# A renumbered order of work in five instruction streams of a fused transformer kernel

## The chip, the cores and the metric

The kernel runs on the 8 cores of one Trainium2 chip as one program. Each core computes one of the 8 sequences of the batch, alone. The metric is the device time of the slowest core in microseconds (us).

A core has five engines with an instruction stream each: TensorE (PE; its weight loads are listed apart as PEld), VectorE (DVE), ScalarE (ACT), GpSimd (POOL), and SyncE (SP), which here only issues DMAs. An engine takes its instructions strictly in the order in which they are written. Between engines only semaphores speak: an instruction that waits holds all that are behind it on its engine.

## The reference

One sequence of 512 tokens with 128 features goes through four residual steps:

```python
x = x + attention0(layernorm(x))   # 16 heads of 8, each token sees the last 128 keys; a latent branch:
                                   # 32 features attend to 64 pooled tokens; a sigmoid gate mixes the two
x = x + moe(layernorm(x))          # 8 experts of width 352, silu(gate) * up, top 2 of 8
x = x + ssm(layernorm(x))          # 64 states with a Cayley eigenvalue, as a causal convolution; + D * u
for l in range(2):                 # token shift, 8 heads of 64 in windows of 64, l2norm and rotary,
    x = x + attention(shift(x)) @ wo
    h = layernorm(shift(x)) * g + b
    a, g2 = split(h @ w1 + b1)     # 2 x 341 columns
    x = x + (a * gelu(g2)) @ w2 + b2
```

The real code forms the spectrum of the SSM by FFTs; the kernel does the same sum by turning factors and a triangular matrix.

## The kernel before

The 512 tokens are four tiles of 128. The first attention works through 32 pairs of heads (`PAIR_AT`: `scores0`, `local_max`, `local_exp`) and 16 quads (`QUAD_AT`: turning the weights by `turned0`, `weights_of_block`, `values0`). The latent branch (`POOLED_AT`) is one chain: queries (PE L1073), latent scores (L1079), `pooled_shift` on DVE (L1404 twice, L1409, L1410), the exponential on ACT (L758), eight transposes on PE (L1086), values, norm, output projection.

From there on the tokens go in two halves, h = 0 and 1. The experts run through 24 chunks for each half (`CHUNK_AT`): gate and up matmuls (L1021, L1022), silu in parts on ACT, DVE (L1517) and POOL (L587), the down projection (L1034), and after every third chunk DVE adds the weighted expert to x (L1529, two instructions). The down projections of one expert use one of two banks in turn, so the first of expert e waits until expert e - 2 has been added (`m_added`).

The two window layers l = 0, 1 with two halves h give four parts j = 2l + h. Each part has the same steps, j by j:

- two transposes of y (L1265), the V projection (L1273, twice), and four projections of queries and keys (units u = 0 to 3, L1285), with ACT squares (L797) behind them;
- `parts` on DVE for each u: the two rotary products (L1695, L1701) and the sum of squares (L1705), for u of 2 and 3 with the steps of the inverse norm of half the heads in between (L1668 to L1679); POOL adds the two products (`rotated`, L616), DVE multiplies by the inverse norm (`normed`, L1716), PE turns them (L1295), ACT copies them (L814);
- for the windows i = 0 to 3: scores (L1170), maximum (L1731), exponential (L825), POOL multiplies by the inverse sum (`weights`, L623), PE turns (L1181), ACT copies (L834), PE multiplies by the values (L1203), DVE copies out (L1746);
- output projection (L1216), y_mid (L1760), the shifted rows on PE (L1222, L1225), moments `f_mom` and layernorm on DVE, W1 (L1239, L1244), gelu (L853), `mlp` (L1782), W2 (L1252), and the addition of y (L1788).

Part j needs y of part j - 2 (parts 0 and 1: the output of the SSM of half 0 or 1). Part 1 therefore doesn't need W2 of part 0.

What orders the work: each engine's program is one function `step(s)`, called for every s from `FIRST_STEP` to `END_STEP`, and it writes a block of instructions when a number of a table plus the block's lag equals s:

```python
        def placed(s, at, lag):
            return [i for i, step in enumerate(at) if step + lag == s]
        def once(s, at, lag):
            return range(at + lag == s)
```

These numbers are used at build time alone. On the chip they wait for nothing: only their order within each engine is left of them. Blocks with the same s stand in the order of the code. The `START_AT` group is the first layernorm and its transposes, `COLUMN_AT` the eight column blocks of queries and keys, `TAIL_AT` the gate, the output projection and the second layernorm of each half, `SSM_AT`, `UNIT_AT`, `WINDOW_AT` and `FF_AT` the rear.

## Time and profile before

| | us |
|---|---|
| time, median of 3 runs (range) | 342.38 (340.46 to 343.15) |
| the profiled execution | 343.52 |
| span of its slowest core, 6 | 341.7 |
| span of core 0 | 335.7 |
| fastest and slowest core | 333.6 to 341.7 |
| busy on core 6: PE, DVE, ACT, POOL | 269.9, 204.2, 155.4, 151.1 |

Spans of cores count from the first to the last instruction; the time of an execution is a little longer. The busy shares are 79, 60, 45 and 44%. The mean granted clock of TensorE is 0.855 of full speed on core 6 (0.863 on core 0); it has the levels 1.2 and 2.4 GHz, and a mean between them is a mixture of both. The chain of waits on the page covers only the last few per cent of the span, so the timeline and the table by stretches have to be read.

### The profile page before, as it was taken

What the parts mean: (1) busy time and instruction counts of PE and PEld (TensorE: products, weight loads), DVE (VectorE), ACT (ScalarE), POOL (GpSimd) and SP (SyncE); (2) the same over time, 40 slices, a digit from 0 to 9 for tenths busy, and PEclk for the clock granted to TensorE, in tenths of its full rate; (3) what the DMA queues carried; (4) which work ended last, traced back from release to release, by engine and by line L of the source; (5) the groups of instructions that cost most, each with busy time, mean ns of one, the idle gap of its engine ahead of it and who ended that gap; (6) DMA issues with size and microseconds to landing.
All of it is one profiled execution on the core that took longest, in us unless ns stands there. A gap on an engine that the chain in (4) does not pass through costs nothing. (4 is left out here: it accounts for less than half of the span.)

```text
span 341.7 us, 5180 instructions; the slowest of 8 cores (333.6 to 341.7 us)
## 1 busy us (share of the span) xinstructions
PE 269.9 (79%) x1685; PEld 193.8 (57%) x1685; DVE 204.2 (60%) x599; ACT 155.4 (45%) x437; POOL 151.1 (44%) x241
## 2 busy tenths in 40 slices
PE   5869399998899998999777856766668887757645
PEld 1335286666578876896566744412457773456533
DVE  2566945456856656666886441499974637964221
ACT  1433344545544443436415705325365763545423
POOL 2895946553463489743632620042341515302220
PEclk9898755555889999999969996978989999869978
DMA  5389862000000000000100000021000000200000
GB/s 118 63 242 329 304 166 28 2 0 2 0 2 2 2 1 0 2 0 2 32 1 0 2 2 0 11 52 32 0 1 2 3 2 0 62 0 16 2 0 15
DMA packets 10699, 12.79 MB, mean 37 GB/s; under 512 B 4464, under 2 KB 8624, under 8 KB 10288
## 3 DMA queue, kind: packets, MB, share of 16 engines
q1 hardware_dynamic: 10672, 12.47, 13.3%
q8 instruction: 13, 0.21, 0.3%
q14 instruction: 14, 0.11, 0.1%
HBM read 10.63 MB, written 0.26 MB: 32 GB/s over the span
## 5 line engine op out<-in xcount | busy, mean ns | idle before, releaser
L587 POOL TENSOR_TENSOR low<-low,wqk 128x256 f32<-128x256 f32 (+1 forms) x48 | 34.8, 734 | 31.8 <-PE ps L1034 16.5
L616 POOL TENSOR_TENSOR qr<-rope_a,rope_b 128x512 f32<-128x512 f32 x16 | 20.3, 1267 | 43.5 <-DVE ss L1705 43.5
L733 ACT ACTIVATE low<-ps 128x256 f32<-128x256 f32 (+1 forms) x48 | 18.4, 383 | 40.2 <-PE ps L1022 33.6
L505 POOL TENSOR_TENSOR rings<-rings,key_before 128x512 f32<-128x512 f32 x16 | 20.4, 1272 | 29.3 <-ACT rings L698 29.1
L1034 PE MATMUL ps<-down_w,low 128*128 128x128 f32 (+1 forms) x192 | 28.4, 282 | 5.5 <-DVE x L1529 4.4
L1034 PEld LDWEIGHTS ps<-down_w,low 128*128 128x128 f32 (+1 forms) x192 | 26.8, 195 | 9.5 <-issue 6.0
L1517 DVE SCALAR_TENSOR_TENSOR low<-low,ps 128x256 f32<-128x256 f32 (+1 forms) x48 | 19.8, 417 | 20.6 <-ACT wqk L734 20.2
L623 POOL TENSOR_TENSOR rings<-rings,wmax 128x512 f32<-128x512 f32 x16 | 16.8, 1054 | 34.3 <-DVE wmax L1738 34.2
L1021 PE MATMUL ps<-xt,gate_w 128*128 128x256 f32 (+1 forms) x96 | 31.0, 406 | 0.5 <-DVE low L1517 0.4
L1022 PE MATMUL ps<-xt,up_w 128*128 128x256 f32 (+1 forms) x96 | 30.2, 397 | 0.0
L825 ACT ACTIVATE rings<-ps,wmax 128x128 f32<-128x128 f32 x64 | 22.7, 375 | 12.5 <-DVE wmax L1731 12.4
L689 ACT ACTIVATE rings<-ps,maxes 128x128 f32<-128x128 f32 x64 | 19.7, 365 | 11.7 <-DVE maxes L1395 10.8
L929 PE MATMUL ps<-qk 32*128 32x256 f32 (+1 forms) x64 | 18.7, 413 | 3.2 <-ACT rings L689 3.2
L1285 PE MATMUL ps<-wqkv,ht 128*128 128x512 f32 x32 | 18.0, 645 | 3.5 <-DVE ss L1705 3.5
L1022 PEld LDWEIGHTS ps<-xt,up_w 128*128 128x128 f32 (+1 forms) x96 | 18.4, 191 | 3.7
L929 PEld LDWEIGHTS ps<-qk 32*128 32x128 f32 x64 | 12.6, 264 | 11.1 <-ACT rings L689 6.2
L1295 PE MATMUL ps<-ident,qr 128*128 128x128 f32 x64 | 11.7, 312 | 8.8 <-ACT q_bd L814 5.2
L1170 PEld LDWEIGHTS ps<-room,q_bd 128*128 128x128 f32 x128 | 17.8, 201 | 0.6
L1021 PEld LDWEIGHTS ps<-xt,gate_w 128*128 128x128 f32 (+1 forms) x96 | 15.5, 190 | 4.6 <-DVE low L1517 2.2
L1394 DVE COPY_PREDICATED ps<-take_prev,ps 128x256 f32<-128x256 int32 x24 | 10.2, 425 | 12.7 <-PE ps L929 12.6
L1170 PE MATMUL ps<-room,q_bd 128*128 128x128 f32 x128 | 17.7, 284 | 0.0
L797 ACT ACTIVATE room<-ps 128x512 f32<-128x512 f32 x16 | 9.6, 598 | 17.5 <-PE ps L1285 17.5
(256 smaller groups left out, 631.1 us busy)
## 6 DMA issues: line engine op xcount, KB each, us to landing
down_w<-in_down_w SPq DMA_DIRECT2D x1, 1536.0 KB, 18.0
wqkv<-in_wqkv SPq DMA_DIRECT2D x2, 768.0 KB, 13.9
vte<-vt SPq DMA_DIRECT2D x12, 128.0 KB, 2.3
gate_w<-in_gate_w SPq DMA_DIRECT2D x1, 1408.0 KB, 12.5
up_w<-in_up_w SPq DMA_DIRECT2D x1, 1408.0 KB, 15.9
w<-in_w SPq DMA_DIRECT2D x2, 341.0 KB, 8.3
wqk<-in_wqk SPq DMA_DIRECT2D x1, 512.0 KB, 4.3
wo<-in_wo SPq DMA_DIRECT2D x2, 256.0 KB, 13.1
```

The source lines that it names most:

```text
L505: G.tensor_tensor(p_cur[:, q % 2], pt[:, q % 2], key_before[:].unsqueeze(1).to_broadcast([P, 4, P]), ALU.mult).then_inc(a_cur, 1)
L587: G.tensor_tensor(hid[0:n, k % 2, :], sil[0:n, k % 2, :], up[0:n, k % 2, :], ALU.mult).then_inc(m_hid, 1)
L616: G.tensor_tensor(qr[:, u, :], rope_a[u % 2][:], rope_b[u % 2][:], ALU.add).then_inc(d["rot"], 1)
L689: last = A.activation(prob[:, q % 2, first + a], ps[:, pair_bank(p), a * 2 * P + P:(a + 1) * 2 * P], ACT.Exp, bias=maxes[:, p % 4, a:a + 1])
L733: A.activation(sil[0:n, k % 2, :], ps[0:n, k % 2, 0:TH], ACT.Tanh, scale=0.5)
L825: last = A.activation(probs[:, w % 4, n * P:(n + 1) * P], ps[:, score_bank(j, i), n * P:(n + 1) * P], ACT.Exp, bias=wmax[:, w % 4, n:n + 1 ...
L929: last = T.matmul(ps[:, bank_, o:(a + 1) * 2 * P], qk[slot, t, qb * P:(qb + 1) * P].bitcast(F32R), qk[slot, 4 + t, first:(qb + 1) * P].bit ...
L1021: T.matmul(ps[0:n, k % 2, 0:TH], gate_w[:, lo:lo + n], xt_h, start=True, stop=True)
L1022: T.matmul(ps[0:n, k % 2, TH:2 * TH], up_w[:, lo:lo + n], xt_h, start=True, stop=True).then_inc(m_made, 1)
L1034: last = T.matmul(ps[:, 2 + ge % 2, i * P:(i + 1) * P], hid[0:n, k % 2, i * P:(i + 1) * P], down_w[0:n, c, :], start=(c % 3 == 0 and i == ...
L1170: last = T.matmul(ps[:, bank_, n * P:(n + 1) * P], q_bd[:, n, w].rearrange("p h q -> p (h q)"), kt[:, n, first:first + P], start=False, st ...
L1517: V.scalar_tensor_tensor(sil[0:n, k % 2, :], sil[0:n, k % 2, :], 1.0, ps[0:n, k % 2, 0:TH], ALU.add, ALU.mult).then_inc(m_silu, 1)
```

## The change

All tables and nearly all lags have other numbers, and the scale is about twice as fine (s runs from -4618 to 14362 instead of -1591 to 7067). One lag that was the same for both halves becomes a pair. No block of instructions is added, removed or altered; banks, buffers, waits and arithmetic are the same. The blocks are 307 on PE, 243 on DVE, 207 on ACT and 129 on POOL; SP's order is unchanged. After line 370 the lines of the new kernel have numbers higher by 2. The tables, and then the lags of the blocks that are spoken of later:

```diff
...
-        START_AT, PAIRS_AT, POOLED_AT = -1463, 458, 607
-        FF_AT = [2976, 4184, 4674, 6358]
-        FIRST_STEP, END_STEP = -1591, 7067
+        START_AT, PAIRS_AT, POOLED_AT = -3579, 1697, 1697
+        FF_AT = [6117, 7263, 8146, 13287]
+        FIRST_STEP, END_STEP = -4618, 14362
...
-                for _ in once(s, TAIL_AT[h], 51):
+                for _ in once(s, TAIL_AT[h], (52, 29)[h]):
 
...
-                for _ in once(s, POOLED_AT, 101):
+                for _ in once(s, POOLED_AT, -119):
 
                     act.wait_ge(l_shifted, 1)
                     A.activation(lat_p, lat_p, ACT.Exp, scale=HD0 ** -0.5).then_inc(l_probs, 1)
...
-                for _ in once(s, POOLED_AT, 118):
+                for _ in once(s, POOLED_AT, 91):
 
                     pe.wait_ge(l_probs, 1)
                     for i in range(8):
                         last = T.transpose(ps[:, 1 + i // 4, (i % 4) * P:(i % 4 + 1) * P],
                                            lat_p[:, i * P:(i + 1) * P], ident[:])
...
-                for _ in once(s, POOLED_AT, 58):
+                for _ in once(s, POOLED_AT, -276):
                     pooled_shift()
...
-                    for _ in once(s, CHUNK_AT[h][3 * e + 2], (85, 82)[h]):
+                    for _ in once(s, CHUNK_AT[h][3 * e + 2], (113, 99)[h]):
 
                         ge = h * NE + e
                         dve.wait_ge(m_down, 3 * (ge + 1))
...
-                for _ in once(s, FF_AT[j], (44, 131, 144, -14)[j]):
+                for _ in once(s, FF_AT[j], (-77, 159, 17, 268)[j]):
 
                     pe.wait_ge(d["f_cols"], j + 1)
...
-                for _ in once(s, FF_AT[j], (485, 243, 206, 708)[j]):
+                for _ in once(s, FF_AT[j], (470, 215, 300, 434)[j]):
 
                     pe.wait_ge(d["mlp"], at(j, "mlp", 3))
...
-                for _ in once(s, UNIT_AT[j][0], (-15, -93, -156, -154)[j]):
+                for _ in once(s, UNIT_AT[j][0], (-84, -552, -188, -336)[j]):
 
                     pe.wait_ge(d["y_in"], j + 1)
...
-                for i in placed(s, UNIT_AT[j][0:2], (-2, -18, -46, -7)[j]):
+                for i in placed(s, UNIT_AT[j][0:2], (-54, -157, -127, -104)[j]):
 
                     pe.wait_ge(d["h_ready"], j + 1)
...
-                for u in placed(s, UNIT_AT[j], (-4, -13, -15, -30)[j]):
+                for u in placed(s, UNIT_AT[j], (-61, -152, -116, -163)[j]):
 
                     if u == 0:
                         pe.wait_ge(d["h_ready"], j + 1)
...
-                for u in placed(s, UNIT_AT[j], (5, -302, 3, -21)[j]):
+                for u in placed(s, UNIT_AT[j], (0, -109, -100, -105)[j]):
                     parts(j, u)
...
-                for _ in once(s, FF_AT[j], (398, 266, 308, 521)[j]):
+                for _ in once(s, FF_AT[j], (415, 161, 430, 1074)[j]):
 
                     dve.wait_ge(d["w2"], j + 1)
                     dve.wait_ge(d["biased"], j + 1)
                     V.tensor_tensor(y[:, t, :], y_bias[:, t, :], ps[:, out_bank(j), 0:TH].rearrange("p (t d) -> p t d", t=2),
                                     ALU.add).then_inc(d["y_in"] if l == 0 else x4_ready, 1)
...
-                    for i in placed(s, WINDOW_AT[j], (248, 154, 55, 210)[j]):
+                    for i in placed(s, WINDOW_AT[j], (-164, -89, -38, 1098)[j]):
                         weights(j, i)
-                    for u in placed(s, UNIT_AT[j], (36, 22, -17, 6)[j]):
+                    for u in placed(s, UNIT_AT[j], (-63, -267, -186, 677)[j]):
...
-                    for i in placed(s, WINDOW_AT[j], (132, 89, 58, 50)[j]):
+                    for i in placed(s, WINDOW_AT[j], (324, 141, 147, 297)[j]):
                         window_turned(j, i)
...
-                for _ in once(s, FF_AT[j], (-259, -108, -185, -268)[j]):
+                for _ in once(s, FF_AT[j], (-445, -131, -373, -625)[j]):
 
                     pe.wait_ge(d["ot"], at(j, "ot", WH))
...
```

Three places of the resulting order. In each pair the first is the kernel before, the second the changed one.

PE, around the end of part 0 (`w1_0`, `w2_0`: the weights of layer 0, `wqkv0` its projections):

```order
L1232 MATMUL ps<-ident,up_w 128x128 x2
L1239 MATMUL ps<-up_w,w1_0 128x256 x2
L1239 MATMUL ps<-up_w,w1_0 85x256
L1244 MATMUL ps<-up_w,w1_0 85x256
L1244 MATMUL ps<-up_w,w1_0 128x256 x2
L1252 MATMUL ps<-w2_0,up_w 128x128 x6
L1265 MATMUL ps<-ident,y 128x128 x4
L1273 MATMUL ps<-wqkv0,ht 128x512
L1285 MATMUL ps<-wqkv0,ht 128x512
L1273 MATMUL ps<-wqkv0,ht 128x512
L1285 MATMUL ps<-wqkv0,ht 128x512 x3
```

```order
L1267 MATMUL ps<-ident,y 128x128 x2
L1241 MATMUL ps<-up_w,w1_0 128x256 x2
L1241 MATMUL ps<-up_w,w1_0 85x256
L1246 MATMUL ps<-up_w,w1_0 85x256
L1246 MATMUL ps<-up_w,w1_0 128x256 x2
L1275 MATMUL ps<-wqkv0,ht 128x512
L1287 MATMUL ps<-wqkv0,ht 128x512
L1275 MATMUL ps<-wqkv0,ht 128x512
L1287 MATMUL ps<-wqkv0,ht 128x512 x3
L1254 MATMUL ps<-w2_0,up_w 128x128 x6
L1267 MATMUL ps<-ident,y 128x128 x2
```

The transposes of y for part 1 (two of the four of L1265, the other two being those for part 2) now stand ahead of W1 (L1239 before, L1241 now), and the projections of part 1 ahead of W2 (L1252 before, L1254 now).

DVE, the experts of half 1 beside `parts` of part 0 (`rope_a0` and `rope_a1` with `rope_c01`: the units 2 and 3; the norm steps between them are left out):

```order
L1705 TENSOR_REDUCE ss<-room 128x8
L1517 SCALAR_TENSOR_TENSOR low<-low,ps 128x256
L1695 TENSOR_TENSOR rope_a0<-ps,rope_c01 128x512
...
L1705 TENSOR_REDUCE ss<-room 128x8
L1695 TENSOR_TENSOR rope_a1<-ps,rope_c01 128x512
...
L1705 TENSOR_REDUCE ss<-room 128x8
L1529 SCALAR_TENSOR_TENSOR x<-ps,w_te,x 128x128 x2
L1517 SCALAR_TENSOR_TENSOR low<-low,ps 128x256
L1517 SCALAR_TENSOR_TENSOR low<-low,ps 96x256
```

```order
L1707 TENSOR_REDUCE ss<-room 128x8
L1519 SCALAR_TENSOR_TENSOR low<-low,ps 128x256
L1519 SCALAR_TENSOR_TENSOR low<-low,ps 96x256
L1531 SCALAR_TENSOR_TENSOR x<-ps,w_te,x 128x128 x2
L1697 TENSOR_TENSOR rope_a0<-ps,rope_c01 128x512
...
L1707 TENSOR_REDUCE ss<-room 128x8
L1519 SCALAR_TENSOR_TENSOR low<-low,ps 128x256 x2
L1697 TENSOR_TENSOR rope_a1<-ps,rope_c01 128x512
...
L1707 TENSOR_REDUCE ss<-room 128x8
L1531 SCALAR_TENSOR_TENSOR x<-ps,w_te,x 128x128 x2
```

The first L1529 (L1531 now), which adds expert 4, stood behind the units 2 and 3 and stands ahead of both; the next stands right behind them.

ACT, the front (L689, L691 now: local exponentials, two for each pair; `vt`: the latent weights):

```order
L754 ACTIVATE vte<-ps,rq_b 32x512
L689 ACTIVATE rings<-ps,maxes 128x128 x8
L698 COPY rings<-ps 128x512
L689 ACTIVATE rings<-ps,maxes 128x128 x4
L698 COPY rings<-ps 128x512
L758 ACTIVATE vt<-vt 128x1024
L689 ACTIVATE rings<-ps,maxes 128x128 x2
L762 COPY vt<-ps 128x1024
```

```order
L756 ACTIVATE vte<-ps,rq_b 32x512
L691 ACTIVATE rings<-ps,maxes 128x128 x6
L760 ACTIVATE vt<-vt 128x1024
L691 ACTIVATE rings<-ps,maxes 128x128 x2
L700 COPY rings<-ps 128x512
L691 ACTIVATE rings<-ps,maxes 128x128 x4
L700 COPY rings<-ps 128x512
L764 COPY vt<-ps 128x1024
```

The exponential of the latent weights (L758, L760 now) stood behind twelve local ones and two copies, and stands behind six local ones.

Of the other moves, in words. POOL: the window weight 0 of part 1 (L623) stood behind the eight rotary sums of parts 1 and 2 and now stands ahead of the last of them. ACT: the copy L834 of window weight 1 of part 1 stood behind the copies of the queries of unit 0 of part 2 (L814) and stands ahead of them. Half 1's SSM steps on PE, DVE and POOL change places with window steps of part 0. W2 of part 1 and the transposes of y for part 3 stand ahead of the last value product of part 2 instead of around its output projection, and the projections of part 3 move with them.

## Rows read from the trace of the kernel before

Columns of timelines: start and duration in us, engine, line, operation, operands, count, and in brackets the idle time ahead and who ended it. Columns of tables by stretches: from:to, length, busy us and count of PE, PEld, DVE, ACT, POOL, then the granted clock of PE, the DMA share and GB/s.

**Rows 1.** The spans of the cores
```profile
...
core 6: 341.7 us, clock 0.855
...
```

**Rows 2.** The table by stretches of core 0
```profile
...
40.00:85.00 45.00, 43.94 (x302) 30.40 (x300) 25.14 (x66) 21.82 (x60) 23.49 (x21) 0.52 0.15 35
85.00:150.00 65.00, 61.69 (x408) 52.00 (x407) 41.89 (x129) 30.40 (x95) 41.26 (x62) 1.00 0.00 1
...
214.00:240.00 26.00, 16.91 (x53) 7.19 (x51) 24.68 (x73) 11.05 (x26) 8.87 (x7) 0.87 0.13 31
...
```

**Rows 3.** The same table of core 5
```profile
...
85.00:98.00 13.00, 12.13 (x77) 9.04 (x78) 7.92 (x24) 6.85 (x21) 4.91 (x6) 0.74 0.00 1
...
```

**Rows 4.** Timeline of core 0, 30 to 43 us (all timelines below are core 0's)
```profile
...
33.12 1.28 DVE L1404 TENSOR_TENSOR vt<-ps,lat_mask 128x512 f32<-128x512 f32 x2
...
35.69 1.45 DVE L1410 TENSOR_TENSOR vt<-vt,lat_s 128x1024 f32<-128x1024 f32 x1
...
37.17 1.06 ACT L758 ACTIVATE vt<-vt 128x1024 f32<-128x1024 f32 x1 [2.83 <-DVE vt L1410]
...
38.28 1.97 PE L1086 MATMUL ps<-ident,vt 128*128 128x128 f32 x8 [3.57 <-ACT vt L758]
...
```

**Rows 5.** Timeline, 161 to 171 us
```profile
...
161.90 0.59 PE L1022 MATMUL ps<-xt,up_w 128*128 128x256 f32 x2
...
163.41 0.68 DVE L1705 TENSOR_REDUCE ss<-room 128x8 f32<-128x512 f32 x1
...
166.84 0.68 DVE L1705 TENSOR_REDUCE ss<-room 128x8 f32<-128x512 f32 x1
167.44 0.60 DVE L1529 SCALAR_TENSOR_TENSOR x<-ps,w_te,x 128x128 f32<-128x128 f32 x2
...
168.18 0.68 PE L1034 MATMUL ps<-down_w,low 128*128 128x128 f32 x4 [4.38 <-DVE x L1529]
...
169.49 1.06 PE L1022 MATMUL ps<-xt,up_w 128*128 128x256 f32 x2
...
```

**Rows 6.** Timeline, 202 to 216 us
```profile
...
202.18 2.93 PE L1239 MATMUL ps<-up_w,w 128*128 128x256 f32 x6 [0.71 <-ACT up_w L842]
...
204.90 2.16 PE L1244 MATMUL ps<-up_w,w 128*85 128x256 f32 x6
...
208.48 1.60 PE L1252 MATMUL ps<-w,up_w 128*128 128x128 f32 x12 [1.42 <-DVE up_w L1782]
...
210.13 0.42 DVE L1788 TENSOR_TENSOR y<-down_w,ps 128x256 f32<-128x256 f32 x1 [1.70 <-PE ps L1252]
...
211.15 1.12 PE L1273 MATMUL ps<-wqkv,ht 128*128 128x512 f32 x2
...
213.80 0.69 DVE L1695 TENSOR_TENSOR rope_a<-ps,rope_c 128x512 f32<-128x512 f32 x1 [3.25 <-ACT room L797]
...
```

**Rows 7.** Timeline, 241 to 253 us
```profile
...
241.45 1.26 POOL L616 TENSOR_TENSOR qr<-rope_a,rope_b 128x512 f32<-128x512 f32 x1 [2.39 <-DVE ss L1705]
...
242.67 2.31 POOL L623 TENSOR_TENSOR rings<-rings,wmax 128x512 f32<-128x512 f32 x2
...
243.77 1.07 PE L1181 MATMUL ps<-ident,rings 128*128 128x128 f32 x4 [2.25 <-POOL rings L623]
...
248.13 1.05 DVE L1716 TENSOR_TENSOR qr<-qr,nw 128x256 f32<-128x256 f32 x1
...
248.36 1.17 ACT L814 COPY q_bd<-ps 64x512 f32<-64x512 f32 x2 [1.49 <-PE ps L1295]
...
249.61 0.42 DVE L1716 TENSOR_TENSOR qr<-qr,nw 128x256 f32<-128x256 f32 x1
...
250.29 0.63 PE L1181 MATMUL ps<-ident,rings 128*128 128x128 f32 x4 [1.53 <-ACT room L834]
...
```

**Rows 8.** Timeline, 270 to 282 us
```profile
...
275.07 1.95 PE L1216 MATMUL ps<-wo,loc_t 128*128 128x128 f32 x16
...
279.87 0.69 DVE L1695 TENSOR_TENSOR rope_a<-ps,rope_c 128x512 f32<-128x512 f32 x1 [0.70 <-ACT room L797]
...
```

230 lines of the change are left out of this document (116 added, 114 removed), and 8 rows, old and new, of the table CHUNK_AT.

## Prediction

> **What bounds the kernel now.** I read the spans of the cores first [rows 1]. The slowest core, 6, takes 341.7 us and core 0 takes 335.7; the profiled execution was 343.52 us, 1.14 above the median of 342.38. All eight cores run the same five streams, and I found the same idle stretches in the same order on each of them; on core 6 they lie a few us later, because TensorE waited there early on for a load of weights. So I work on core 0, take savings from it, and give them to core 6.
>
> Then I read the table by stretches [rows 2], to see which engine sets the pace where. From 40 to 150 us TensorE does: 61.69 of the 65 us from 85 to 150 are matmuls at full clock, and the new order holds the same matmuls. Nothing can be had there except clock. From 214 to 240 VectorE does: 24.68 of 26 us. Between such stretches are holes in which all wait for one chain; the chain of waits and the timeline show each with its releaser. An order can only win by filling holes or by starting a full stretch earlier. I looked for each hole in the new order and laid the recorded durations along it, every wait kept.
>
> **The change part by part.** No instruction is added or removed and SyncE's order is the same, so DMAs are issued as before. Every term is a move.
>
> 1. *Latent branch, 30 to 38 us* [rows 4]. TensorE waits 3.57 us before the eight transposes of the latent weights (L1086), for the exponential (L758) that ends 1.06 after 37.17; that waits for the three VectorE steps of `pooled_shift`, 33.12 to 37.14 (L1404 to L1410). Now `pooled_shift` stands three blocks of local maxima earlier, and the exponential behind six of ScalarE's local exponentials instead of twelve. Laid out, the exponential starts near 32.4, and the transposes have local work ahead of them instead of the hole. But a hole of about the same size comes before the first transposes of local weights, since the maxima that stood ahead of `pooled_shift` now stand behind it. What is left is that the transposes end about 38.9 instead of 40.2 and the loads on VectorE are spread: −1.5. Bounds: 0 (hole only moved) to −3.57 (hole gone).
>
> 2. *Experts of half 1 beside the first rotary parts, 160 to 170* [rows 5]. The down projection L1034 at 168.18 waits 4.38 us for the accumulation of expert 4 (L1529, 167.44). On VectorE that sat behind the parts blocks 2 and 3. Each parts block with its steps of the inverse norm is about 3.4 us (one L1705 at 163.41, the next 3.43 later). After the hole the matmuls run at half clock: L1022 takes 1.06 for the pair at 169.49 and 0.59 at 161.90. Now the accumulation stands ahead of both blocks. VectorE may wait there for down block 17, and a smaller hole, near 2 us, opens at down block 20, whose accumulation now stands behind block 3. Laid out to the first window score, 179.1 becomes 177.3: −1.8. Bounds: −0.5 (the second hole takes nearly all) to −4 (the hole goes and so does the half clock behind it).
>
> 3. *First windows and SSM of half 1, 180 to 202.* On TensorE, POOL and VectorE window blocks and SSM blocks change places; the four window weights on POOL now stand ahead of the skip path. Laid out, the output projection starts where it did, within 0.1 us: 0, bounds ±0.7. What covers the later SSM steps is the window work of part 0. A risk stands at its end: the two transposes of y for part 1 (L1265) now stand ahead of W1 of part 0 (L1239, 202.18 [rows 6]); y of half 1 is ready at about 201.4 in my layout, so they end 0.1 us before W1 could start. Each us that y comes later holds W1, and all behind it, for one us.
>
> 4. *Projections of part 1 ahead of W2 of part 0, 202 to 214* [rows 6]. The large term. Now W1 ends 207.06 (L1244: 204.90 and 2.16), W2 waits 1.42 for gelu times value and starts at 208.48, y is added at 210.13, the transposes of y follow, the V projection L1273 starts 211.15, and only at 213.80 has VectorE the first rotary part of part 1 (L1695), after 3.25 idle. All of it is a chain. The transposes of half 1 never needed W2 of half 0: they wait for y of the other half. In the new order they and the projections need only TensorE after W1, so the V projection can start at 207.06, 4.09 earlier. VectorE then works 24.68 of 26 us to 240 [rows 2], so the end of that stretch moves by the same. What was taken out returns: the addition of y (L1788, 0.42) now stands between parts blocks 2 and 3. 4.1 − 0.4 = 3.7, so −3.7. Bounds: −2.5 (W2, 1.60, delays the third projection of queries and keys, as TensorE's clock is low there, and half of it shows) to −4.2. POOL has nothing to do at this place; W2 is not needed before part 2, whose V projection comes over 5 us later.
>
> 5. *First window weights of part 1 ahead of a rotary sum, 241 to 244* [rows 7]. POOL does the sum L616 (241.45, 1.26) and then two weights L623 (242.67); TensorE waits 2.25 for the first of these at 243.77. The weights now go first. POOL would save 1.26 before them, but in my layout they wait 0.16 for the reciprocal of their sums: −1.1. Bounds: −0.3 to −1.26. What waits instead is the rotary sum, and its multiplication on VectorE is due later.
> The row that speaks against it: the norm multiplication L1716 at 248.13 took 1.05 beside a POOL weight, where its like take 0.42 or 0.43 with POOL idle. With the weights drawn ahead more such pairs can meet. The Trainium skill ("SBUF — State Buffer", section "Who interferes with whom") says that VectorE and GpSimd share a port pair as an exclusive lock, so one of them stands while the other holds it; the slowed row agrees. If one multiplication more meets a weight, 0.63 goes back and this term is −0.5, the total −7.7.
>
> 6. *The second turn of window weights ahead of a copy of queries* [rows 7]. ScalarE's copies L814 (248.36, 1.17) stood ahead of the copy L834 that TensorE waited 1.53 for, until 250.29. Now the copy of weights goes first: −0.7, as the queries' transposes are late by as much for the other pair. Bounds 0 to −1.2.
>
> 7. *From part 2 to part 3, 265 to 282* [rows 8]. W2 of part 1 and the transposes of y for part 3 move ahead of the last values of part 2, and the output projection of part 2 (L1216, 275.07, 1.95) stands behind them. It starts about 0.9 later, and the first rotary part of part 3 (L1695, 279.87), which before stood behind it, about 0.5 later, since `f_mom` and the projections trade places: +0.5. Bounds −1.5 (transposes and projections of part 3 really lead) to +1. The tail from the scores of part 3 has the same order but for one block of output.
>
> **The sum.** −1.5 −1.8 + 0 −3.7 −1.1 −0.7 +0.5 = −8.3. 343.52 − 8.3 = 335.2 as a profiled execution; 1.1 less against the median: **334.1 us**. All terms but 1 lie behind 150 us, where one stream feeds the next, so I add them. At all lower ends it is −0 −0.5 +0.7 −2.5 −0.3 −0 +1 = −1.6, at all upper ends −3.57 −4 −0.7 −4.2 −1.26 −1.2 −1.5 = −16.4; seven places apart from each other make neither likely.
>
> **Rivals.**
>
> *Given back.* Holes filled at one place open at the next, as term 1 and 2 already show; the down block 20, the accumulation behind block 3 and the third projection behind W2 each keep 1 to 2 us more than I give them. For it speaks that the 214 to 240 stretch is the only one where VectorE is over 90% busy, so only term 4 is sure to be carried. Then terms 1, 2, 5 and 6 (5.1 together) shrink to about 1: −4.2, **338.2**. Against it: the holes at 163.8, 241 and 248 have a single releaser each, and the new order removes just what stood ahead of it.
>
> *Nothing in the end.* Core 6 is the slowest by its late load and cores 2 and 5 have a stretch of half clock more: core 5 was granted 0.74 from 85 to 98 us [rows 3] where core 0 had 1.00 from 85 to 150 [rows 2]. At 0.74, half clock lasted 6.8 of 13 us and cost some 3. If the new order falls into one such stretch on the slowest core and the gain is that of the first rival, it is −4.2 + 3 = −1.2: **341.2**; with two of them +1.8, 344.2.
>
> *Slower.* One mechanism: the hole of term 1 now comes 4 us earlier, so the half clock, granted from 40 to 85 (0.52 [rows 2]), begins earlier and does not end at 85 but reaches into the stretch where TensorE is busy 61.69 of 65 us. There each us of full-clock work costs one more. My sum gives 8.3; it is used up when 8.3 us of that work run at half clock, and the kernel is 1% slower from 11.7. With 14 us of it the time is 334.1 + 14 = **348**. For it: the clock of this region differs between cores already [rows 2, 3]. Against it: the longest such excess now is 6.8 us long, costing 3, and TensorE's work behind 40 us is as dense as before.
>
> *It does not do what it says.* An order laid out for the clock may leave the clock where it is. The numbers of the tables only set the order of each stream, and I have read that order, so the moves are real; the mean granted clock can stay at 0.86 and the sum holds all the same, since only term 2 counts any of it. This has no time of its own; were the holes to stay as well, it is the second rival.
>
> **How the numbers follow.** A change of under 1% (3.4 us) can hardly be told from none with this kernel. Forecast (329 to 337): 0.60. Given back: 0.20, all of it faster than 339.0. Nothing in the end: 0.13, within 1% (339.0 to 345.8). Slower: 0.07. So faster 0.80, same 0.13, slower 0.07. The range begins at 328.5: 334.1 less 2.2 (term 2 at its upper end), less 2.0 (term 7 at its own), less 1.4 (most of what term 1 can still give). It ends at 341.5, which takes in the first rival and the better half of the second. Left out are the slower case, the rest of the second rival and a little below: 0.2.
>
> **What would show it.** In the profile after: TensorE's V projection of part 1 directly behind W1, with no hole, and VectorE's idle before the first rotary part of part 1 gone (3.25 before): if it is not, term 4 is wrong and with it nearly half the sum. No wait of over 3 us of L1034 for L1529, but one near 2 at down block 20. The first wait of the latent transposes gone and one of over 3 us before the local ones. The two waits of L1181 (2.25, 1.53) under 1 each. Stretches with the same matmuls at the same granted clock equally long to 2%. I am wrong if W1 of part 0 waits for the transposes of half 1, if VectorE's stretch after 210 has new idle time of over 1 us, or if the half clock lasts over 5 us longer than before on the slowest core.

## The result and the profile after

The changed kernel takes 332.92 us (median, 329.89 to 334.24) against 342.48 for the kernel before beside it: ratio 0.9734, 95% interval 0.9686 to 0.9782, or −9.1 us on 342.38. The forecast was 334.1, −8.3. Here and below ratios leave out executions in which one die was slowed, while medians take all; of e9_latent_back and e10_parts3_back only one execution each was free of it, so they have no ratio.

The spans, four of eight cores:

```profile
...
core 1: 332.3 us, clock 0.818
core 2: 324.8 us, clock 0.874
core 3: 326.1 us, clock 0.869
core 5: 324.6 us, clock 0.874
...
```

Cores 0 and 1 (330.4 us at 0.824, 332.3 at 0.818) had a lower granted clock than the others from about 207 us to the end (0.81 from 240 to 280 us, where the other six had 1.00). It is the same program, so nothing below rests on those two; I read core 3, whose lines answer to those of core 0 before. In the three stretches that answer to [rows 2]:

```profile
...
40.00:85.00 45.00, 41.73 (x312) 29.12 (x313) 24.72 (x67) 21.81 (x64) 24.94 (x24) 0.65 0.17 41
85.00:150.00 65.00, 62.80 (x399) 53.59 (x399) 40.55 (x126) 30.63 (x94) 41.48 (x63) 0.96 0.00 1
206.00:232.00 26.00, 17.69 (x61) 8.65 (x59) 24.49 (x68) 10.00 (x19) 8.19 (x7) 0.87 0.13 31
...
```

TensorE again sets the pace to 150 us, and VectorE, busy 24.49 of 26 us, in a stretch that now begins 8 us earlier.

Term 1 (timeline at 28 to 38 us; [rows 4]):

```profile
...
28.23 1.29 DVE L1406 TENSOR_TENSOR vt<-ps,lat_mask 128x512 f32<-128x512 f32 x2
...
30.80 1.27 DVE L1412 TENSOR_TENSOR vt<-vt,lat_s 128x1024 f32<-128x1024 f32 x1
...
32.10 1.06 ACT L760 ACTIVATE vt<-vt 128x1024 f32<-128x1024 f32 x1 [3.19 <-DVE vt L1412]
...
34.30 1.09 PE L946 MATMUL ps<-ident,rings 128*128 128x128 f32 x4 [3.81 <-ACT rings L700]
...
36.36 1.97 PE L1088 MATMUL ps<-ident,vt 128*128 128x128 f32 x8
...
```

`pooled_shift` is early (it ends at 32.07, L1412, against 37.14), and the transposes of the latent weights have no wait. The hole is where the prediction put it, before the local transposes: 3.81 us.

Term 2 (160 to 172 us; [rows 5]):

```profile
...
164.85 0.68 DVE L1707 TENSOR_REDUCE ss<-room 128x8 f32<-128x512 f32 x1
...
165.44 0.60 DVE L1531 SCALAR_TENSOR_TENSOR x<-ps,w_te,x 128x128 f32<-128x128 f32 x2
165.61 1.26 POOL L618 TENSOR_TENSOR qr<-rope_a,rope_b 128x512 f32<-128x512 f32 x1 [1.55 <-DVE ss L1707]
...
166.83 0.90 POOL L589 TENSOR_TENSOR low<-low,wqk 96x256 f32<-96x256 f32 x1
...
167.78 0.71 PE L1036 MATMUL ps<-down_w,low 96*128 96x128 f32 x4 [2.09 <-POOL low L589]
...
```

The wait of 4.38 is gone, one of 2.09 stands two down blocks later, at block 20. Its releaser is another than foreseen: not the accumulation, but POOL's product L589, which stood behind the rotary sum L618.

Term 4 (198 to 216 us; [rows 6]):

```profile
...
198.59 2.93 PE L1241 MATMUL ps<-up_w,w 128*128 128x256 f32 x6 [0.20 <-ACT up_w L844]
...
201.31 2.49 PE L1246 MATMUL ps<-up_w,w 128*85 128x256 f32 x6
...
203.64 1.02 PE L1275 MATMUL ps<-wqkv,ht 128*128 128x512 f32 x2
...
206.19 0.69 DVE L1697 TENSOR_TENSOR rope_a<-ps,rope_c 128x512 f32<-128x512 f32 x1 [1.01 <-ACT room L799]
...
211.02 1.50 PE L1254 MATMUL ps<-w,up_w 128*128 128x128 f32 x12
...
213.34 0.41 DVE L1790 TENSOR_TENSOR y<-down_w,ps 128x256 f32<-128x256 f32 x1
...
```

The V projection follows W1 without a hole (201.31 + 2.49 = 203.80; the timeline overlaps the two by 0.16), and the rotary part begins 7.60 us after the start of W1, where it was 213.80 − 202.18 = 11.62. VectorE still waits 1.01 us ahead of that part (3.25 before).

Terms 5 and 6 (235 to 242 us; [rows 7]) and term 7 (262 to 272; [rows 8]):

```profile
...
235.57 1.04 POOL L625 TENSOR_TENSOR rings<-rings,wmax 128x512 f32<-128x512 f32 x1 [2.68 <-DVE wmax L1740]
...
236.67 0.66 PE L1183 MATMUL ps<-ident,rings 128*128 128x128 f32 x4 [1.11 <-POOL rings L625]
...
239.50 0.66 PE L1183 MATMUL ps<-ident,rings 128*128 128x128 f32 x4
...
```

```profile
...
263.12 1.60 PE L1254 MATMUL ps<-w,up_w 128*128 128x128 f32 x12 [0.49 <-DVE up_w L1784]
...
265.86 2.05 PE L1218 MATMUL ps<-wo,loc_t 128*128 128x128 f32 x16 [0.16 <-DVE loc_t L1748]
...
270.05 0.64 DVE L1697 TENSOR_TENSOR rope_a<-ps,rope_c 128x512 f32<-128x512 f32 x1
...
```

The first wait for a weight is 1.11 instead of 2.25, the second is none instead of 1.53. W2 of part 1 is at 263.12, ahead of the output projection.

One thing was not foreseen. Between the first rotary part of part 1 and its first window maximum VectorE is as free of waits as before, and yet needs 25.8 us instead of 24.1 (25.3 on cores 4 and 6, which were granted 0.93 in this stretch and core 3 0.87):

```profile
...
216.94 1.26 POOL L618 TENSOR_TENSOR qr<-rope_a,rope_b 128x512 f32<-128x512 f32 x1 [2.17 <-DVE ss L1707]
217.00 1.49 DVE L1718 TENSOR_TENSOR qr<-qr,nw 128x256 f32<-128x256 f32 x1
...
218.90 0.42 DVE L1718 TENSOR_TENSOR qr<-qr,nw 128x256 f32<-128x256 f32 x1
...
223.40 1.82 DVE L1718 TENSOR_TENSOR qr<-qr,nw 128x256 f32<-128x256 f32 x2
...
223.56 1.38 POOL L618 TENSOR_TENSOR qr<-rope_a,rope_b 128x512 f32<-128x512 f32 x1 [5.36 <-DVE ss L1707]
...
227.00 1.81 DVE L1718 TENSOR_TENSOR qr<-qr,nw 128x256 f32<-128x256 f32 x2
...
227.15 1.38 POOL L618 TENSOR_TENSOR qr<-rope_a,rope_b 128x512 f32<-128x512 f32 x1 [2.22 <-DVE ss L1707]
...
```

L1718 is the norm multiplication (L1716 before). One takes 0.42. Right behind a reduction that releases POOL's rotary sum, one takes 1.49 and the pair 1.82. The kernel before had that once in part 1; the new order puts the pairs of units 2 and 3 behind the first two rotary parts of part 2, and has it three times there.

### The profile page after: what moved, and what is told of

Read it like the earlier page. It is cut to its first block and busy times, and to the rows that moved or that the text cites. A ratio compares the mean times of both kernels' runs of the same rounds, so it can differ in the third digit from the quotient of the medians.

```text
span 332.3 us, 5178 instructions; the slowest of 8 cores (324.6 to 332.3 us)
## 1 busy us (share of the span) xinstructions
PE 275.5 (83%) x1685; PEld 199.3 (60%) x1685; DVE 202.6 (61%) x599; ACT 155.0 (47%) x437; POOL 150.4 (45%) x241
## 5 line engine op out<-in xcount | busy, mean ns | idle before, releaser
L589 POOL TENSOR_TENSOR low<-low,wqk 128x256 f32<-128x256 f32 (+1 forms) x48 | 35.1, 738 | 29.4 <-PE ps L1036 16.3
L618 POOL TENSOR_TENSOR qr<-rope_a,rope_b 128x512 f32<-128x512 f32 x16 | 20.5, 1280 | 37.3 <-DVE ss L1707 37.3
L625 POOL TENSOR_TENSOR rings<-rings,wmax 128x512 f32<-128x512 f32 x16 | 16.9, 1054 | 39.3 <-DVE wmax L1740 39.2
L735 ACT ACTIVATE low<-ps 128x256 f32<-128x256 f32 (+1 forms) x48 | 18.5, 385 | 34.1 <-PE ps L1024 21.8
L1519 DVE SCALAR_TENSOR_TENSOR low<-low,ps 128x256 f32<-128x256 f32 (+1 forms) x48 | 19.8, 417 | 20.6 <-ACT wqk L736 20.1
L507 POOL TENSOR_TENSOR rings<-rings,key_before 128x512 f32<-128x512 f32 x16 | 20.3, 1270 | 26.1 <-ACT rings L700 25.9
L1023 PE MATMUL ps<-xt,gate_w 128*128 128x256 f32 (+1 forms) x96 | 29.8, 392 | 2.4 <-DVE low L1519 2.3
L1024 PE MATMUL ps<-xt,up_w 128*128 128x256 f32 (+1 forms) x96 | 28.5, 379 | 0.0
L691 ACT ACTIVATE rings<-ps,maxes 128x128 f32<-128x128 f32 x64 | 19.5, 369 | 11.5 <-DVE maxes L1397 11.4
L1287 PE MATMUL ps<-wqkv,ht 128*128 128x512 f32 x32 | 19.6, 699 | 3.8 <-DVE ss L1707 3.8
L1172 PEld LDWEIGHTS ps<-room,q_bd 128*128 128x128 f32 x128 | 21.0, 234 | 0.9
L1172 PE MATMUL ps<-room,q_bd 128*128 128x128 f32 x128 | 20.8, 317 | 0.0
L1297 PE MATMUL ps<-ident,qr 128*128 128x128 f32 x64 | 12.7, 333 | 8.3 <-DVE qr L1718 4.8
L1718 DVE TENSOR_TENSOR qr<-qr,nw 128x256 f32<-128x256 f32 x32 | 19.4, 628 | 0.3
L946 PE MATMUL ps<-ident,rings 128*128 128x128 f32 x64 | 15.8, 394 | 3.9 <-ACT rings L700 3.8
L1733 DVE TENSOR_REDUCE wmax<-ps 128x4 f32<-128x512 f32 x16 | 11.0, 687 | 12.4 <-PE ps L1172 12.4
L931 PE MATMUL ps<-qk 32*128 32x256 f32 (+1 forms) x64 | 17.5, 418 | 0.6 <-ACT rings L691 0.5
## 6 DMA issues: line engine op xcount, KB each, us to landing
down_w<-in_down_w SPq DMA_DIRECT2D x1, 1536.0 KB, 20.1
```

Source lines behind the costliest of these rows:

```text
L507: G.tensor_tensor(p_cur[:, q % 2], pt[:, q % 2], key_before[:].unsqueeze(1).to_broadcast([P, 4, P]), ALU.mult).then_inc(a_cur, 1)
L589: G.tensor_tensor(hid[0:n, k % 2, :], sil[0:n, k % 2, :], up[0:n, k % 2, :], ALU.mult).then_inc(m_hid, 1)
L618: G.tensor_tensor(qr[:, u, :], rope_a[u % 2][:], rope_b[u % 2][:], ALU.add).then_inc(d["rot"], 1)
L691: last = A.activation(prob[:, q % 2, first + a], ps[:, pair_bank(p), a * 2 * P + P:(a + 1) * 2 * P], ACT.Exp, bias=maxes[:, p % 4, a:a + 1])
L1023: T.matmul(ps[0:n, k % 2, 0:TH], gate_w[:, lo:lo + n], xt_h, start=True, stop=True)
L1024: T.matmul(ps[0:n, k % 2, TH:2 * TH], up_w[:, lo:lo + n], xt_h, start=True, stop=True).then_inc(m_made, 1)
```

## The experiments

To take the new order apart, each engine's stream was cut at places where both orders have the same blocks behind them. Between cuts a kernel holds the old or the new order, on all four engines alike; nothing else differs. So each edit is given as the stretch (named by TensorE's blocks) that is `old` or `new`; the lines are numbered as in the kernel before.

Each kernel's fastest core of its profiled run, or one within 0.1 us of it, in us from the start of the pooled product (L1059), which takes the luck of the first loads out. Columns: first rotary part of part 0, first window maximum of part 0, W1 of part 0, first rotary part of part 1, first window maximum of part 1, transposes of the layernorm's output, ahead of W1, of parts 1 and 2 (L1232), the end (the output's last DMA is issued). Of the changed kernel it is core 3.

| kernel | parts 0 | max 0 | W1 0 | parts 1 | max 1 | LN 1 | LN 2 | end |
|---|---|---|---|---|---|---|---|---|
| before | 131.0 | 156.4 | 178.2 | 189.8 | 214.0 | 241.3 | 261.4 | 310.0 |
| changed | 130.6 | 156.2 | 177.1 | 184.7 | 210.5 | 235.7 | 254.0 | 302.8 |
| e1_latent | 133.1 | 158.5 | 180.2 | 191.9 | 216.0 | 243.3 | 263.5 | 312.0 |
| e2_front | 131.2 | 157.5 | 179.2 | 191.3 | 215.4 | 242.6 | 262.8 | 311.7 |
| e5_experts | 131.0 | 156.3 | 178.1 | 189.8 | 213.9 | 241.2 | 261.3 | 309.9 |
| e7_win0 | 130.5 | 156.1 | 177.0 | 188.9 | 213.1 | 240.3 | 260.4 | 309.2 |
| e3_w2_late | 130.6 | 155.9 | 177.7 | 185.0 | 209.2 | 236.3 | 256.4 | 306.3 |
| e6_rear | 131.0 | 156.4 | 178.2 | 189.8 | 215.2 | 242.4 | 261.0 | 310.0 |
| e4_w2_back | 129.8 | 155.4 | 176.3 | 188.2 | 213.6 | 238.7 | 257.1 | 305.3 |
| e9_latent_back | 129.3 | 154.9 | 175.8 | 183.5 | 208.8 | 234.0 | 252.4 | 301.5 |
| e10_parts3_back | 129.2 | 154.7 | 175.4 | 182.0 | 207.4 | 234.4 | 255.2 | 302.4 |
| e8_norms_first | 130.5 | 156.0 | 176.9 | 184.5 | 208.6 | 233.8 | 252.4 | 302.1 |
| e11_norms_y | 131.5 | 157.1 | 178.0 | 185.4 | 211.4 | 236.5 | 255.1 | 303.3 |
| e12_both | 129.3 | 154.9 | 175.8 | 183.6 | 207.7 | 232.8 | 251.4 | 301.9 |

The cores of one kernel differ by up to 5 us at the first column, with their clock; later stretches agree between cores of the same clock to some 0.2 us. Kernels with the very same order up to the first column differ there too: 129.2 to 131.5 in the rows of the changed one, e4, e8, e10 and e11. A difference of about 1 us in the first columns is therefore not shown by one row against another.

**One part of the new order alone, in the kernel before.**

```diff
  e1_latent   old everywhere
+             new: start .. local scores 11 (latent branch)
```

> The kernel before with the new order of the latent branch alone (about the first 45 us; everything behind has the old order). My term 1: the transposes of the latent weights end 1 to 1.5 us earlier against the start of the pooled product, the cores reach the second layernorm about 1.5 us earlier, total -1.5 us (341). Rival, the clock: what the new front changes is when TensorE runs at half clock; then the cores, which reached the experts between 69.6 and 74.6 us after the pooled product before, all reach them at one time near 71.8, and the slowest core gains 2.5 to 3 us here or more (338.5 to 339.5), while the fastest core loses 2. Rival, no use: the hole is only moved, total within 0.5 us.

343.65 us against 341.29, ratio 1.0055 [1.0013, 1.0098]: a little slower, where −1.5 us was expected.

```profile
...
32.86 1.09 PE L944 MATMUL ps<-ident,rings 128*128 128x128 f32 x4 [3.79 <-ACT rings L698]
...
34.92 1.97 PE L1086 MATMUL ps<-ident,vt 128*128 128x128 f32 x8
...
51.42 1.43 PE L1107 MATMUL ps<-rout_w,vte 32*128 32x128 f32 x5 [1.23 <-ACT vte L767]
...
```

This is core 5. The hole of 3.79 stands before the local transposes, the latent ones start without a wait, and the remote projection L1107 has a new wait of 1.23 us. The latent transposes start 1.9 us earlier (14.9 instead of 16.8 behind the pooled product) and end 1.9 earlier, and the cores gain nothing from it. The clock did not become equal either: seven of eight cores reach the first rotary part between 135.0 and 136.2.

```diff
  e2_front    old everywhere
+             new: start .. expert chunks of half 1, 12th
```

> The kernel before with the new order from the start to about 130 us, before the first rotary part (latent branch, the rest of the front, the experts of half 0), and the old order behind. The latent order alone came out slower. Theory: its new hole before the remote projection (1.2 us) and an old one of 2.6 us before a local score are gone with the rest of the new front, so the cores reach the first rotary part at 130.6 us after the pooled product, as in the changed kernel, on all of them, instead of 131 to 136: -2 to -3 us for the slowest core (339). Rival: the new front only pays together with what follows; within 1 us of the kernel before.

341.20 against 342.09, 0.9985 [0.9943, 1.0028]: the same, as the rival said. The first rotary part comes at 131.2 to 135.3, so the slowest cores did gain a little (136.1 before) and the fastest none. On the fastest cores the rest of the front pays for what the latent move loses, and no more.

```diff
  e5_experts  old everywhere
+             new: transposes of y 0 .. down block 23 of half 1
```

> The kernel before with term 2 alone (the order from 130 us to the first window score, experts of half 1 beside the rotary parts of part 0). My term: from the first rotary part to the first window maximum 1.8 us less, 23.5 instead of 25.4, total -1.8 us (339.5). Rival, the second hole: TensorE waits over 2 us at down block 20 instead of 4.4 at block 18, and POOL's silu product stands behind a rotary sum; the stretch is 25.6 as in the changed kernel and the total is within 0.5 us of before.

343.78 against 342.09, ratio 1.0007 [0.9964, 1.0050]: the same, as the rival said. Core 7:

```profile
...
148.19 0.44 PE L1265 MATMUL ps<-ident,y 128*128 128x128 f32 x2 [1.87 <-DVE y L1614]
...
168.09 0.71 PE L1034 MATMUL ps<-down_w,low 96*128 96x128 f32 x4 [2.09 <-POOL low L587]
...
```

The 4.38 became 2.09, as in the changed kernel. But the transposes of y for part 0 (L1265), which stand earlier in the new order, wait 1.87 for y (L1614) of an SSM that is no earlier; they start 1.2 us earlier than before, and the first rotary part not at all (130.9 and 131.0).

Core 3 of e2_front has the old order here and the new one ahead, and its clock to 166 us is that of core 3 of the changed kernel:

```profile
...
168.65 1.19 PE L1034 MATMUL ps<-down_w,low 128*128 128x128 f32 x4 [4.37 <-DVE x L1529]
...
```

It has the hole of 4.37, and reaches the first window maximum at 159.2, the changed kernel's core at 156.2; both had reached gate and up chunk 13 of half 1, where the new order of e2_front ends, at 125.5 and 125.6. But these 3.1 us are not the worth of the move, since the mixture is slower here than the kernel before. From that chunk to the first window maximum the kernel before takes 32.1 us on the three cores with 3.4 us of half clock there (32.5 and 33.0 on the five with 6.8), e2_front 33.6 to 34.1, e5_experts 32.0, and the changed kernel 30.6 on all eight cores, with 3.4 us of half clock or none. TensorE is idle for 5.9, 6.4, 4.9 and 3.2 us of it (core 7 before, cores 3 of the others). So with the new front in place the new order here is worth 1.5 us at like clock against the kernel before, and alone nothing.

```diff
  e7_win0     old everywhere
+             new: first window score .. layernorm of part 0
```

> The kernel before with the order of the first windows and the SSM of half 1 alone (first window score to W1 of part 0). My term 3: nothing, the stretch stays 21.8 us. The changed kernel took 20.9 there, so the rival is that this order gains 0.9 us by itself (340.4); the clock at its start, which differs between the two kernels, would be the other way to the 0.9.

342.01 against 342.09, 1.0033 [1.0000, 1.0065]. The stretch takes 20.9 instead of 21.8 us; core 0, which has the clock of the kernel before's core 7, ends at 309.9 like that one's 310.0, as of the 0.9 it loses 0.3 ahead and 0.5 behind.

```diff
  e3_w2_late  old everywhere
+             new: W1 0, V 1, QK 1, W2 0, transposes of y 1 and 2; y 0 between parts 1.2 and 1.3
```

> The kernel before with term 4 alone: projections of part 1 ahead of W2 of part 0, y added between the parts blocks 2 and 3. My theory: the first rotary part of part 1 starts 4.0 us earlier after W1 (7.6 instead of 11.6 to 12.0), 0.4 of it is paid back by the addition of y, the first window maximum of part 1 comes 3.6 us earlier, and all of it reaches the end: -3.6 us (338.8). Rival: part of it is lost where VectorE then waits for the transposes and projections of part 2 behind W2, and 2.0 to 2.5 reach the end (340.2).

338.92 against 341.29, 0.9924 [0.9881, 0.9967]: the one part that pays alone, −2.6 us (the interval allows −1.1 to −4.1).

```profile
...
202.74 1.02 PE L1273 MATMUL ps<-wqkv,ht 128*128 128x512 f32 x2
...
205.28 0.69 DVE L1695 TENSOR_TENSOR rope_a<-ps,rope_c 128x512 f32<-128x512 f32 x1 [1.01 <-ACT room L797]
...
```

This is core 5; W1 starts there at 197.98, so the rotary part comes 7.3 us behind it, 4.3 earlier than before. To the first window maximum it stays 24.1, without loss: the norm multiplications are where they were. At the layernorm of part 1 it is 58.6 behind W1 instead of 63.1, 4.5 less; at the end 3.2 less, or 3.7 with what this core was ahead at W1. Between the layernorms of parts 2 and 3 it takes 40.0 us instead of 38.5; it spends 12 us there at half clock, the kernel before 8. Core 7 of the same run, with 8 us, takes 38.8.

```diff
  e6_rear     old everywhere
+             new: V 2 .. end
```

> The kernel before with the new order from the projections of part 2 to the end (my terms 5, 6 and 7, and the interleaved norm multiplications). My terms: -1.1 -0.7 +0.5 = -1.3. What the changed kernel's trace shows: +1.6 to the first window maximum of part 1 (port), -2.1 to the layernorm of part 1, -1.8 to the layernorm of part 2, and +0.3 behind it: -2.0 (339.3). Rival: the stretch between parts 1 and 2 gains only where it began earlier; -0.5 or less.

340.84 against 342.09, 0.9967 [0.9928, 1.0006]: not told apart from the same, nearer to the rival; core 4 ends at 310.0 as before. The norm multiplications cost 1.2 to the window maximum (25.3 instead of 24.1). From there to the layernorm of part 1 it is 27.2 us, where the changed kernel took 25.1 in the same order. e4_w2_back took 25.1, and has this order too. The table by stretches for 20 us of this part, core 4 of e6_rear and then core 2 of e4_w2_back:

```profile
...
237.00:257.00 20.00, 15.50 (x139) 12.63 (x139) 13.86 (x43) 11.46 (x43) 6.79 (x6) 0.83 0.01 1
...
```

```profile
...
234.00:254.00 20.00, 14.75 (x157) 12.46 (x157) 14.68 (x45) 13.29 (x55) 7.08 (x7) 1.00 0.01 1
...
```

Columns as in [rows 2]. The granted clock is 0.83 in one and 1.00 in the other. The instructions behind are the same; what came ahead was not. That a difference in clock alone goes with such a difference in time can be seen within one execution of one kernel, e11_norms_y (below). This is the same stretch of its program, from the window maximum to the layernorm of part 1, on core 1 and then on core 3:

```profile
...
231.70:258.60 26.90, 21.75 (x204) 18.78 (x202) 18.79 (x61) 17.27 (x72) 10.27 (x11) 0.87 0.01 2
...
```

```profile
...
233.10:258.20 25.10, 19.11 (x203) 16.45 (x201) 18.70 (x61) 17.01 (x71) 10.27 (x11) 1.00 0.01 2
...
```

Cores 1 and 7 took 26.9 us, the other six 25.1.

**One part of the old order in the changed kernel.**

```diff
  e4_w2_back  new everywhere
-             old: W1 0, V 1, QK 1, W2 0, transposes of y 1 and 2
```

> The changed kernel with term 4 taken back: W2 of part 0 ahead of the projections of part 1 again, everything else in the new order. My theory: +3.6 us against the changed kernel (336.5), the first rotary part of part 1 again 11.6 us behind the start of W1. Rival: the rest of the new order had been laid out around the gain, so that more is lost: +5 (338).

334.37 against 341.29, 0.9812 [0.9748, 0.9876], 2.7 us more than by the changed kernel's ratio. The two intervals overlap, so the times alone don't show the loss; the place does. It is 11.9 us long instead of 7.6, +4.3; 0.4 comes back to the window maximum, where y is added ahead, and against the changed kernel's core 3 the end is +2.5, +3.3 if the 0.8 by which this core was ahead at W1 is counted.

```diff
  e9_latent_back   new everywhere
-                  old: start .. local scores 11
  e10_parts3_back  new everywhere
-                  old: second scores of part 2 .. end
```

> The changed kernel with the latent branch in the old order (the first 45 us), everything behind in the new one. Alone, the new latent order made a new hole of 1.2 us before the remote projection and the cores reached the second layernorm 1.5 to 2 us later. Theory: in the changed kernel that hole is gone, since the rest of the new front fits to it; put back, the old latent order costs its 3.6 us hole while the new rest still gains, so the first rotary part comes 0.5 to 1.5 us later than in the changed kernel: +1 us (333.5). Rival: the new latent order is a loss there too, and without it the kernel is 1 us faster (331.5).

> The changed kernel with the old order from the second scores of part 2 to the end (my term 7). My term said +0.5 for the new order, so 0.5 us faster with the old one. The traces of the changed kernel and of the rear alone say that the new order gains 1.6 to 1.8 us from the layernorm of part 1 to that of part 2 and returns 0.3 to 0.4 behind it; then this kernel is 1.3 us slower than the changed one (333.9), with 20.1 instead of 18.3 us between the two layernorms.

e9_latent_back: 333.09 beside 340.90. Its eight cores reach the first window maximum at 154.9 to 156.1, the changed kernel's at 156.2 to 156.5, and end at 301.5 to 303.0 instead of 302.7 to 308.4. That looks like the rival, but it isn't shown: e10_parts3_back, which has the new latent order, has cores at 154.7 too, and the medians are alike (332.92 and 333.09). What is shown is that the old latent order doesn't cost the +1 us of the theory: all eight cores are earlier at that point than the changed kernel's.

e10_parts3_back: 335.81 beside 340.90. From the layernorm of part 1 to that of part 2 it takes 20.8 us on cores 3, 5 and 7 and 20.1 on cores 2, 4 and 6, instead of 18.4, and from there to the layernorm of part 3 37.1 to 37.2 and 40.0 to 40.4, instead of 38.7. From the layernorm of part 1 to the end that is +0.9 to +1.0 on the first three and +2.8 to +3.5 on the others: more than the +1.3 expected on some cores, less on others.

**Two edits against the port.**

```diff
- parts 2.0  norm 1.2  parts 2.1  norm 1.3     (VectorE, changed kernel)
+ norm 1.2  norm 1.3  parts 2.0  parts 2.1     (e8_norms_first, e11_norms_y)
- parts 1.2  y 0  parts 1.3  norm 1.0
+ parts 1.2  parts 1.3  y 0  norm 1.0          (e11_norms_y)
```

> The changed kernel with two blocks of VectorE moved: the norm multiplications of units 2 and 3 of part 1 stand ahead of the first two rotary parts of part 2 again, as in the kernel before, instead of right behind each. Theory of the port: in the changed kernel each of these pairs takes 1.82 us beside a rotary sum of POOL, which the rotary part ahead of it has just released, and 0.75 without one; moved, both take 0.75, the first window maximum of part 1 comes 2.1 us earlier, and the kernel is 2 us faster than the changed one (331.0). Rival: the interleaving feeds TensorE earlier, and without it the later projections of part 2 are late by as much: within 0.7 us of the changed kernel.

> The changed kernel with the norm multiplications of units 2 and 3 of part 1 ahead of part 2, and also the addition of y of part 0 between the last rotary part of part 1 and its first norm multiplication, where VectorE now stands for POOL's rotary sum (L1716 takes 1.49 there instead of 0.42). Theory of the port: y is added while VectorE would stand, so the first window maximum of part 1 comes 0.4 us earlier than with the first edit alone, 23.7 instead of 24.1 us behind the first rotary part, and the total is 0.4 us less than with the first edit alone; 2 us against the changed kernel if the clock behind it stays, 1 if the late half clock takes what it took there. Rival: the transposes of y for part 2 come too late, and the stretch grows.

e8_norms_first, core 7:

```profile
...
220.37 1.43 DVE L1716 TENSOR_TENSOR qr<-qr,nw 128x256 f32<-128x256 f32 x4
...
223.73 1.27 POOL L616 TENSOR_TENSOR qr<-rope_a,rope_b 128x512 f32<-128x512 f32 x1 [6.70 <-DVE ss L1705]
...
225.59 1.28 POOL L616 TENSOR_TENSOR qr<-rope_a,rope_b 128x512 f32<-128x512 f32 x1 [0.58 <-DVE ss L1705]
...
```

All four multiplications of the two units take 1.43 (1.82 + 1.81 in the changed kernel), no rotary sum runs beside them, and the window maximum comes 24.1 us behind the first rotary part, on all eight cores. The changed kernel's core 3 takes 25.8, its cores 4 and 6, with the clock that this kernel has there (0.93), 25.3; so at like clock the move is worth 1.2 us of the 2.1 expected. 332.37 against 341.29, 0.9700 [0.9637, 0.9763]: the interval holds the changed kernel's ratio, 0.9734, so the times decide neither for the 2 us nor for the rival. At the layernorm of part 2 core 7 is 1.4 ahead of the changed kernel (counted from W1), at the end 0.5: from there to the layernorm of part 3 it takes 39.3 instead of 38.7, and 10.4 instead of 10.0 behind. On four other cores (0, 3, 4, 5) it takes 40.6 to the layernorm of part 3.

e11_norms_y, core 3:

```profile
...
217.77 0.41 DVE L1788 TENSOR_TENSOR y<-down_w,ps 128x256 f32<-128x256 f32 x1
...
218.10 1.38 DVE L1716 TENSOR_TENSOR qr<-qr,nw 128x256 f32<-128x256 f32 x1
...
218.24 0.69 PE L1265 MATMUL ps<-ident,y 128*128 128x128 f32 x2 [4.73 <-DVE y L1788]
...
```

Of the 0.41 of y only 0.11 hides in the block (1.38 instead of 1.49 for the norm behind it), and it comes so late that the transposes for part 2 wait 4.73 us. The stretch is 25.9 instead of the 23.7 expected, and the kernel 334.47, 0.9795 [0.9715, 0.9874]. The rival holds.

```diff
  e12_both    e8_norms_first
-             old: start .. local scores 11
```

> The changed kernel with two edits that its own runs point to: the latent branch in the old order (its cores came 0 to 1.3 us earlier to the first window maximum) and the norm multiplications of units 2 and 3 of part 1 ahead of the first rotary parts of part 2 (1.6 us earlier at the first window maximum of part 1, of which 0.6 reached the end, as TensorE had a longer half clock behind it). If both add: cores end at 301.5 to 302 us behind the pooled product instead of 302.7, ratio to the kernel before 0.968 to 0.970 (changed kernel 0.973). Rival: the late clock takes all of it, ratio 0.973 to 0.976.

331.77 against 341.10, 0.9709 [0.9666, 0.9752]. The fastest cores end at 301.9 and 302.0, as expected, the others up to 305.7. The ratio lies between the forecast and its rival, and its interval holds the changed kernel's 0.9734; that it is faster than that is not shown. What the rival named is there: on seven of the eight cores the stretch from the layernorm of part 2 to that of part 3 takes 40.6 us with 19 us at half clock, where the changed kernel's core 3 takes 38.7 with 12.

## Why the prediction was right, and where it was not

The total: −8.3 forecast, −9.1 measured, within the forecast's own range. Its largest term holds; among the others errors of both signs cancel, and a part of the gain comes from where no term stood. That the sum comes so near is in that part luck. Of the signs, V directly behind W1, the wait near 2 at down block 20 and the hole before the local transposes came; VectorE's idle before the first rotary part of part 1 went from 3.25 to 1.01 and not away, and the first wait for a window weight is 1.11, not under 1.

- **Term 4, −3.7.** Right in place and mechanism. At the place −4.0 (−4.3 alone), at the end −3.2 on the best core of e3_w2_late, counted from W1, and −2.6 in its time, −2.5 to −3.3 in the changed kernel. "So the end of that stretch moves by the same" held in e3_w2_late (24.1 us to the first window maximum, as before). What was too large is to carry it on to the end unchanged ("where one stream feeds the next, so I add them"): in e3_w2_late 1.5 us go back between the layernorms of parts 2 and 3.
- **Term 1, −1.5: wrong sign.** The transposes did end earlier, by 1.9 us, and the hole moved, as said. The step that failed is "What is left is that the transposes end about 38.9 instead of 40.2": I took the end of a block as a gain of the core. (40.2 − 38.9 is also 1.3 and not 1.5.) Alone it costs 0.55%, and 2.1 us on the fastest core; in place no effect is shown either way.
- **Term 2, −1.8.** Near in size, with a condition missing. From chunk 13 of half 1 to the first window maximum the changed kernel takes 1.5 us less than the kernel before at like clock, and the second hole came and was 2.09, for "near 2". Alone the same order is worth nothing: a wait of 1.87 for y takes the place. The term depends on a neighbour that I had not put into it.
- **Term 3, 0.** Right in the total (1.0033 [1.0000, 1.0065]), not in the stretch: 0.9 gained there, given back on either side. The risk at W1 did not come: its wait is 0.20 (0.71 before).
- **Terms 5 and 6, −1.8.** The two waits shrank by 1.14 and 1.53, about as forecast, but the rear alone had no gain from window maximum to layernorm (27.2, 27.3 before). The changed kernel takes 25.1 there, at a clock of 1.00 throughout. The kernel before had 3.4 us of half clock in this stretch, e6_rear 6.8. By e11_norms_y 6.8 us of half clock cost 1.8; as an estimate from that, with the cost proportional to the half clock, some 0.9 of the 2.2 us are clock and some 1.3 are these terms, which e6_rear gave back by its longer half clock. Why one is granted the full clock and the other not stays open.
- **The row that speaks against term 5.** I weighed one multiplication of 0.63 beside a weight. What happened was larger and beside another instruction: two pairs beside L618, 1.82 + 1.81 − 1.43 = 2.2 us, of which 1.2 shows in the stretch at like clock (25.3 in e6_rear and on cores 4 and 6 of the changed kernel, 24.1 before and in e8_norms_first). The move that made it (norm multiplications between the rotary parts) was in the order and had no term. The Trainium skill ("SBUF — State Buffer", section "Who interferes with whom") says that a VectorE instruction with two SBUF inputs contends with a GpSimd instruction that reads SBUF, that their shared port pair is an exclusive lock, and that the order of issue decides who blocks. The trace agrees: the POOL sum begins at 216.94 and ends at 218.20, the multiplication of 217.00 ends at 218.49, some 0.3 behind it.
- **Term 7, +0.5: wrong sign, small.** −1.8 to the layernorm of part 2, +0.3 behind; against e10_parts3_back −0.9 to −3.5, depending on the core.
- **Slowest core.** I took the savings on core 0 and gave them to core 6. In the profiled run before, four cores had a further stretch of half clock near 90 us and ended 315.6 to 316.3 us behind the pooled product, the others 310.0 to 312.8. After, five cores end at 302.7 to 303.3. On like cores the change gives 7.2 us (310.0 to 302.8). The rest of the 9.1 goes with cores that are less late in the front. At the first window maximum the slowest core is at 159.4 to 162.9 in the four profiled runs with the old order up to there (before, e3, e6, e7), and at 156.5 to 159.6 in the five with the new one (changed, e4, e8, e10, e11). No term had this. One place of it is known: between chunk 13 of half 1 and that window maximum four cores took 33.0 us before, one 32.5 and three 32.1, and in the changed kernel all take 30.6. The new front alone does not show it (e2_front: 161.5 there, 311.7 to 315.3 at the end), so which part of the order does this stays open.
- **The rival with a time of 338.2** said that the parts but term 4 give 1 us. Singly they gave nothing that can be told from 0, near what it said. Together they gave more than term 4: e4_w2_back, all but term 4, has 0.9812. So the parts are not separate. The transposes of y for part 0 show one way: an earlier issue pays only when what it waits for is earlier too. That this is the whole reason is not shown.

## What to carry to other kernels

Count a moved block as a gain only if the instruction that next waits for it is itself on the path; neither the earlier end of a block nor a shorter wait is yet a saving. An order's parts can be worth nothing singly and several us together, so take an order back piece by piece from the new kernel as well as adding it piece by piece to the old. On VectorE, keep operations with two SBUF inputs away from the instruction that releases GpSimd, and put one that reads PSUM there, if nobody waits for what it delays. Here that brought a window maximum 1.2 us forward; a shorter time of the kernel was not shown for it.

## What the runs showed of the hardware

The same instructions in the same order took 27.2 us with a granted clock of 0.83 in their middle and 25.1 with 1.00, in two kernels that differ only ahead of it, and 26.9 with 0.87 and 25.1 with 1.00 on two groups of cores of one execution. In e3_w2_late and e8_norms_first a gain ahead of 240 us was in part taken back behind 260: e8_norms_first (core 7) was granted 0.83 from 270 to 310 us, which is 13.6 us at half clock, the changed kernel (core 3) 0.87 from 272 to 312, or 10.4.
